# Graph attention over 128 graphs: h split in SBUF and turned by DMA, another order on ScalarE, value banks of their own, and another prologue

**Trace summary.** How to read it: one execution, slowest core, us unless ns; L and a number is a source line. 1 busy time by engine, 2 the same in 40 slices (tenths; PEclk the granted TensorE clock), 3 DMA queues, 4 the chain that set the end, 5 groups by cost and what they waited for, 6 DMA issues and landing times.

```text
span 1090.0 us, 29075 instructions
## 1 busy us (share of the span) xinstructions
PE 1010.0 (93%) x9032; PEld 556.0 (51%) x9032; DVE 877.2 (80%) x1747; ACT 768.9 (71%) x2373; POOL 506.7 (46%) x1036
## 2 busy tenths in 40 slices
PE   1899999999999999999999999999999999999985
PEld 0345555555555555555555555555555555555542
DVE  3578888888888888888888888888888888888774
ACT  1477777777777777777777777777777777777663
POOL 2354454554445445445454544544545454454331
PEclk9999999999999999999999999999999999999998
DMA  4024544444444344444444444444444444443344
GB/s 147 16 61 92 102 106 96 102 101 101 100 96 111 89 94 111 96 101 102 100 102 95 107 92 96 111 91 100 102 100 105 98 104 96 94 111 83 76 84 99
DMA packets 257292, 105.49 MB, mean 97 GB/s; under 512 B 222961, under 2 KB 257266, under 8 KB 257266
## 3 DMA queue, kind: packets, MB, share of 16 engines
q1 hardware_dynamic: 257266, 105.16, 42.7%
HBM read 29.63 MB, written 25.17 MB: 50 GB/s over the span
## 4 chain that ended last, share of the span: by engine, by line
DVE 33%; PE 25%; ACT 22%; issue 16%; DVEq 1%; DMA 1%; SPq 0%; POOL 0%; ACTq 0%; POOLq 0%
ACT s L456 15%; PE ps_qk L266 14%; DVE s L624 13%; PE ps_r L266 11%; DVE neg_max L638 9%; ACT k_hi L435 6%; DVE y L589 3%; DVE v_lo L682 2%; DVE k_lo L601 2%; ACT q_hi L435 2%; DVE ht_lo L693 2%; DVE q_lo L601 2%; DVEq L159 1%; DMA x_in<-in_x 1%; DVE ct_lo L662 1%
## 5 line engine op out<-in xcount | busy, mean ns | idle before, releaser
L793 POOL TENSOR_TENSOR s<-s,inv_sums 128x384 f32<-128x384 f32 x256 | 206.8, 828 | 485.3 <-DVE inv_sums L613 485.2
L456 ACT ACTIVATE s<-s,neg_max 128x128 f32<-128x128 f32 x768 | 297.6, 389 | 102.0 <-DVE neg_max L638 101.8
L601 DVE SCALAR_TENSOR_TENSOR k_lo<-ps_qk,qk_bias,k_hi 128x512 f16<-128x512 f32 x96 | 72.1, 751 | 109.2 <-ACT k_hi L435 109.1
L266 PE MATMUL ps_r<-w_hi_f,ct_hi 128*128 128x384 f16 x384 | 127.1, 331 | 20.1 <-DVE ct_lo L662 19.8
L624 DVE SCALAR_TENSOR_TENSOR s<-ps_s,unscale,mask 128x384 f32<-128x384 f32 x256 | 145.1, 609 | 0.0
L456 ACT ACTIVATION_READ_ACCUMULATOR s<-s,neg_max 128x1 f32 x768 | 143.5, 187 | 0.0
L477 ACT ACTIVATE parts<-s 128x768 f16<-128x768 f32 x128 | 107.3, 839 | 41.8 <-POOL s L793 41.8
L785 POOL TENSOR_TENSOR x_bias<-x_in,out_bias 128x384 f32<-128x384 f32 x128 | 128.1, 1000 | 10.1
L435 ACT ACTIVATE k_hi<-ps_qk,qk_bias 128x512 f16<-128x512 f32 x96 | 65.3, 680 | 91.4 <-PE ps_qk L266 91.4
L638 DVE TENSOR_REDUCE neg_max<-s 128x6 f32<-128x768 f32 x128 | 122.0, 953 | 9.2
L266 PE MATMUL ps_r<-w_hi_f,ct_lo 128*128 128x384 f16 x384 | 126.9, 330 | 0.0
(11 more groups left out here) (90 smaller groups left out, 2297.3 us busy)
## 6 DMA issues: line engine op xcount, KB each, us to landing
x_in<-in_x SPq DMA_DIRECT2D x128, 192.0 KB, 2.4
out<-y SPq DMA_DIRECT2D x128, 192.0 KB, 2.1
adj_in<-in_adj SPq DMA_DIRECT2D x32, 64.0 KB, 2.6
pt<-parts SPq DMA_TRANSPOSE x128, 3.7
w_raw_q<-in_L_gnn_Wq SPq DMA_DIRECT2D x1, 576.0 KB, 4.1
w_raw_v<-in_L_gnn_Wv SPq DMA_DIRECT2D x1, 576.0 KB, 5.7
w_raw_k<-in_L_gnn_Wk SPq DMA_DIRECT2D x1, 576.0 KB, 6.7
w_raw_f<-in_L_gnn_Wf SPq DMA_DIRECT2D x1, 576.0 KB, 8.0
```

What stands on the lines that cost most here:

```text
L266: last = mm(psum, parts_a[a](i), parts_b[b](i), start=n == 0, stop=n == len(todo) - 1)
L456: last = activation(s[:, b, hd, :], s[:, b, hd, :], ACT.Exp, bias=neg_max[:, b, hd:hd + 1], accum_out=sums[:, b, hd:hd + 1])
L601: nc.vector.scalar_tensor_tensor(out=lower, in0=ps_qk[tile % 2][:, :], scalar=qk_bias[:, which, pair:pair + 1], in1=upper, op0=ALU.add, op ...
L793: nc.gpsimd.tensor_tensor(s[:, b, half, :], s[:, b, half, :], inv_sums[:, b, half].unsqueeze(2).to_broadcast([128, PAIRS, NODES]), ALU.mul ...
```

**Timings so far.**

| what | value |
|---|---|
| median of three runs | 1088.64 us (1088.31 to 1094.57) |
| profiled execution | 1092.14 us, its span 1090.0 us, granted clock 0.993 |
| PE busy | 1010.0 us, 93% of the span |
| DVE busy | 877.2 us, 80% |
| ACT busy | 768.9 us, 71% |
| POOL busy | 506.7 us, 46% |
| DMA queue q1 | 42.7% of 16 engines |
| chain that ended last | DVE 33%, PE 25%, ACT 22%, issue 16% |

**Reference program.**

```python
h = jnp.maximum(_layernorm(x, axis=-1), 0.0)
q = _heads(h @ Wq + bq); k = _heads(h @ Wk + bk); v = _heads(h @ Wv + bv)
scores = jnp.einsum('bhqd,bhkd->bhqk', q, k) / np.sqrt(HEAD_SIZE)
bias = jnp.where(graph_mask, 0.0, NEG)[:, None]
probs = jax.nn.softmax(scores + bias, axis=-1)
ctx = jnp.einsum('bhqk,bhkd->bhqd', probs, v)
x = x + (ctx.transpose(0, 2, 1, 3).reshape(B, S, H) @ Wf + bf)
```

**Change tried.**

- **h is split before it is turned.** ACT copies the upper part of h in SBUF (`h_parts[:, b, 0]`) right behind h itself; POOL subtracts it to get the lower part (`h_parts[:, b, 1]`, new `lower_h`); one DMA transpose of both parts (`turn_h`, six 128x128 blocks) writes `ht`. PE's three transposes in each slot, `ps_t`, ACT's `ht_hi` and DVE's `ht_lo` go.
- **ACT's order**: the first q/k tile and `ct_hi` are copied between the first three exponentials and the last three. DVE follows: first lower q/k, then `ct_lo`, then the second reciprocals; the statistics go ahead of the residual.
- **Value banks**: `ps_v0`, `ps_v1` take the value tiles; the waits on `y_ready` and `v_ready` that the shared banks needed go.
- **POOL's order**: factors, mask, `lower_h`, `x_bias` (one graph further ahead, XB = 4), normalised halves. SP has the new transposes: behind the load of x, or, in the first slot of a group, behind the store.
- **Prologue**: no all-reduce on POOL. PE transposes the largest values, DVE takes their maximum and makes a diagonal, a small matmul spreads it. The weight f comes first, the output bias is partly a loaded row on all partitions, x of graphs 3 to 7 is issued without a wait, and q is split ahead of v.

```diff
-XB = 3
+XB = 4
...
-        ht_hi = sb("ht_hi", [128, 2, KT, COLS], F16)
-        ht_lo = sb("ht_lo", [128, 2, KT, COLS], F16)
+        h_parts = sb("h_parts", [128, 2, 2, FEAT], F16)
+        ht = sb("ht", [128, 2, 2 * KT, COLS], F16)
...
-        ps_t = ps("ps_t", [128, 512])
+        ps_v = [ps(f"ps_v{i}", [128, 512]) for i in range(2)]
...
+            def turn_h(t, k):
+                if not valid(t + TURN):
+                    return
+                u, b = t + TURN, (k + TURN) % 2
+                pu, ju = group_of(u, k + TURN)
+                if isinstance(t, int):
+                    wait(sp, h_lo_ready, u + 1)
+                    if ju == 0:
+                        wait(sp, v_ps, t + GROUP)
+                sp.dma_start_transpose(ht[:, pu, :, ju * NODES:(ju + 1) * NODES],
+                                       h_parts[:, b, :, :].rearrange("p a f -> p (a f)")).then_inc(h_turned[b], 16)
...
+                if k % GROUP != 0:
+                    turn_h(t, k)
                 if valid(t - LATE):
...
+                if k % GROUP == 0:
+                    turn_h(t, k)
                 if valid(t - 1):
...
+            def weights(t):
+                if t == -5:
+                    pe.wait_ge(largest_ready, 1)
+                    nc.tensor.transpose(ps_s[0:4, 1, 0:128], largest[:, :], ident[:, :]).then_inc(largest_ps, 1)
+                if t == -4:
+                    pe.wait_ge(diagonal_ready, 1)
+                    mm(ps_s[:, 1, 128:132], ones[0:4, :], diagonal[:, :], start=True, stop=True).then_inc(power_ps, 1)
+                    output_bias()
...
-                    if not two and project:
-                        wait(pe, v_ready, done)
                     wait(pe, y_ready, u)
...
-                        wait(pe, ht_hi_ready, done + GROUP)
-                        wait(pe, ht_lo_ready, done + GROUP)
-                    if two and tile == tiles[0]:
-                        wait(pe, v_ready, done)
-                    else:
-                        wait(pe, qk_out, 2 * done - (0 if two else 1))
+                        for b in range(2):
+                            wait(pe, h_turned[b], 8 * (done + 2) + 16)
+                    wait(pe, qk_out, 2 * done - ((2 if tile == tiles[0] else 0) if two else 1))
...
-                    if two:
-                        wait(pe, y_ready, t - 2)
...
-                        psum = ps_r[:, 0:FEAT]
-                    else:
-                        wait(pe, qk_out, 2 * done)
-                        psum = ps_qk[1 - tiles[0] % 2][:, 0:FEAT]
+                    wait(pe, v_ready, done - 1)
...
-                for n in "vqkf":
+                for n in "qvkf":
...
+                    u, b = t + NORM, (k + NORM) % 2
+                    if not valid(u):
+                        return
+                    act.wait_ge(h_ready, u + 1)
+                    wait(act, h_turned[b], 8 * (u - b))
+                    activation(h_parts[:, b, 0, :], h[:, b, :], ACT.Copy).then_inc(h_hi_ready, 1)
...
                     exponentials(0)
-                    exponentials(1)
                     qk_tile(tiles[0])
                     context()
+                    exponentials(1)
                     v_tile()
...
                     lower_probs()
-                    lower_h()
+                    spread()
                     residual()
-                    spread()
...
                     reciprocals(0)
+                    qk_lower(PROJECTED[j][0])
                     mean_and_variance()
+                    lower_context()
                     reciprocals(1)
-                    qk_lower(PROJECTED[j][0])
-                    lower_context()
                     lower_v()
...
-                if t == -5:
-                    pool.wait_ge(scale_step, 6)
-                    nc.gpsimd.partition_all_reduce(largest_all[:, :], largest[:, :], 128, RMAX
-                                                   ).then_inc(largest_ready, 1)
...
+                def lower_h():
+                    u, b = t + NORM, (k + NORM) % 2
+                    if not valid(u):
+                        return
+                    wait(pool, h_hi_ready, u + 1)
+                    nc.gpsimd.tensor_tensor(h_parts[:, b, 1, :], h[:, b, :], h_parts[:, b, 0, :], ALU.subtract
+                                            ).then_inc(h_lo_ready, 1)
...
+                factors()
+                mask_of_next()
+                lower_h()
+                biased_x()
+                normalised(0)
+                normalised(1)
```

More of the change, by code:

```diff
@@ L123, in graph_attention @@
         h_ready = sem("h_ready")
-        ht_ps = sem("ht_ps")
-        ht_hi_ready = sem("ht_hi_ready")
-        ht_lo_ready = sem("ht_lo_ready")
+        h_hi_ready = sem("h_hi_ready")
+        h_lo_ready = sem("h_lo_ready")
+        h_turned = [sem(f"h_turned{i}") for i in range(2)]
         qk_ps = sem("qk_ps")
@@ L219, in weights, with load_x @@
                             sp.dma_start(qk_bias[:, i, :], column(b)).then_inc(b_loaded, 16)
[L220 to L223, removed]
+                    sp.dma_start(bf_rows[:, :], bf.rearrange("(a n) -> a n", a=1).to_broadcast([128, FEAT])
+                                 ).then_inc(bf_loaded, 16)
+                    for u in range(4, RING):
+                        load_x(u)
+            def turn_h(t, k):
[9 more added lines that the diff above has]
+                                       h_parts[:, b, :, :].rearrange("p a f -> p (a f)")).then_inc(h_turned[b], 16)
+            def load_x(u):
+                sp.dma_start(x_in[:, u, :], x_rows[:, u:u + 1, :].rearrange("n g f -> n (g f)")
+                             ).then_inc(x_loaded[u], 16)
             def slot(t, k):
@@ L231, in slot @@
                                  ).then_inc(adj_loaded[at], 16)
-                if valid(t + LOAD):
+                if valid(t + LOAD) and not (isinstance(t, int) and 3 <= t + LOAD < RING):
                     u, r = t + LOAD, (k + LOAD) % RING
@@ L296, in scores @@
                         wait(pe, ob_ready, 1)
+                        wait(pe, unscale_ready, 3)
                     for pair in range(PAIRS):
@@ L377, in context @@
                     last.then_inc(ct_ps, 1)
-                def transposed_h():
-                    u = t + TURN
-                    if not valid(u):
-                        return
-                    wait(pe, h_ready, u + 1)
-                    wait(pe, ht_lo_ready, u)
-                    for i in range(KT):
-                        last = nc.tensor.transpose(ps_t[:, i * 128:(i + 1) * 128],
-                                                   h[:, (k + TURN) % 2, i * 128:(i + 1) * 128], ident[:, :])
-                    last.then_inc(ht_ps, 1)
                 scores(t, k)
-                transposed_h()
                 projection(t - 3)
-                if start:
-                    output_bias()
                 qk_tile(tiles[0])
@@ L400, in slot @@
                     qk_tile(tiles[1])
-            slots(pe, slot)
+            slots(pe, slot, weights)
         @block.scalar
@@ L425, in slot @@
                 project = valid(t + GROUP)
+                start = isinstance(t, int) and t == -GROUP
                 def qk_tile(tile):
@@ L434, in qk_tile @@
                         wait(act, scores_ps, t)
+                    if start:
+                        wait(act, unscale_ready, 3)
                     activation((q_hi, k_hi)[which][:, 1 - p, pair, :], ps_qk[tile % 2][:, :], ACT.Identity,
```

173 lines of the change are left out of this document (85 added, 88 removed).

**Estimate beforehand.** A ring of waits through DVE and ACT, closed by PE, bounds the kernel. Sixty pairs from 16.06 to 14.75 give 79 us, prologue 16, end 4: 99 off the median 1088.64 makes 990, range 968 to 1035.

**Outcome.** New time over old: 0.9192, so faster.

The changed kernel takes 1001.87 us (median of 4 runs, 1000.85 to 1003.23) against 1088.62 (median of 4, 1088.31 to 1094.57). The ratio is 0.9192, 95% interval 0.9159 to 0.9225. The profiled execution took 1000.85 us, its span is 999.0, at a granted clock of 0.991.

The account below looks back on a forecast made before the run.

Parts of the forecast that it names:

- The ring: Loop of waits through DVE and ACT, closed by PE: bounds the kernel at 16.06 us a pair of slots, 14.61 after.
- the 0.3 that would have spoken against it: Sign of a wrong prediction: PE's projection waits for `ct_lo` by more than 0.3 us.
- the two floors: Shortest pair of slots after the change: 14.52 us by PE's own work, 14.61 by the ring through DVE and ACT.
- All sixty pairs alike: Slots 2 to 122: each of 60 pairs falls from 16.06 to 14.75 us, 79 us in all.
- a sign of being wrong: After the change, contexts on PE waiting for `pt` would show the prediction wrong; no size given.
- The collision on the ring: One-tile slots: POOL's `lower_h` meets DVE's lower probabilities, which take 1.05 to 1.3; price 0.1 to 0.2 us a pair.
- POOL goes twice: Rival: DVE's subtraction waits behind both `lower_h` and `x_bias`, about 15.9 us a pair, time 1059; chance 0.08.
- POOL and ACT's ring: Rival: exponentials, copies, POOL's steps and h, 13.98 us a pair, become 15.0 through hand-overs, time 1005; chance 0.12.
- Prologue: Start of the kernel: weights' split at 21.1 instead of 32.41, fewer waits and transposes; 16 us gained, between 8 and 20.
- End: Slots 123 to 127: `ct_lo` comes up to 1.08 us earlier in each; 4 us gained, between 0 and 6.
- Transposes of h: SP, one more DMA issue per slot: about 0.75 us each, with slack for the probabilities' transpose queued behind.
- PE's busy time: Whole kernel, sign in the profile after: PE's busy time falls by about 80 us and its share rises.

Follow-up runs that it names:

- the ring not cut: Changed kernel with the old order of ACT and DVE put back (six exponentials ahead of the two copies): 1060.62 us, ratio 0.973.
- PE not relieved: Kernel before with only the new order of ACT and DVE, PE keeping its transposes and shared value banks: 1069.65 us, ratio 0.9819.
- the kernel with both orders: Changed kernel with POOL's loop order x_bias, first normalised half, lower_h, second half, and prologue loads issued behind the h transposes: 994.57 us, ratio 0.9123.
- The kernel with POOL's other order: Changed kernel with POOL's loop order x_bias, first normalised half, lower_h, second half, SP's x loads waiting for lower_h: 996.61 us, ratio 0.9146.

**Why the prediction was right, and where its sizes were off.**

The time lay 11.9 us above the 990 that was named, inside the range. Of these, 8 are in the sum (99 predicted, 91.0 of span measured) and 4 in the base: the profiled execution of before lay 3.5 above the median, as the prediction said, and the one of after 1.0 below its own, so that a difference of spans is not quite one of medians.

- **The ring is the bound, and the new order cuts it.** Right for the kernel before. The kernels with parts of the change show it from both sides: the ring not cut is 15.77 a pair, PE not relieved 15.72, both done 14.805 (14.755 in the loop). PE's idle time ahead of the projection is 0.18 and 0.26 in the loop's rows, under the 0.3 that would have spoken against it.
- **Which of the two floors is the higher.** The prediction had PE's at 14.52 and the ring's at 14.61 behind the change. Where no collision is left, PE's is the one that shows. PE's timeline of the kernel with `lower_h` and `x_bias` on one column, contexts and projections of two pairs:

```profile
473.65 0.25 PE L405 MATMUL ps_c<-pt,v_hi 128*64 128x128 f16 x2
...
484.95 0.34 PE L301 MATMUL ps_r<-w_hi_f,ct_hi 128*128 128x384 f16 x1 [0.18 <-DVE ct_lo L688]
...
488.46 0.25 PE L405 MATMUL ps_c<-pt,v_hi 128*64 128x128 f16 x2
...
499.52 0.34 PE L301 MATMUL ps_r<-w_hi_f,ct_hi 128*128 128x384 f16 x1
...
503.03 0.25 PE L405 MATMUL ps_c<-pt,v_hi 128*64 128x128 f16 x2
```

  From 488.46 to 503.03 PE has no wait, and the pair takes 14.57: that is PE's own row of work, and the ring is no longer than that. In three of the four lengths (14.57, 14.57, 14.64) the timeline marks no wait of PE. The fourth, 14.81, is the one in which the hardware loop begins again; PE waits there for `ct_lo`, and why wasn't tried. The 14.52 was low for the same 0.37: with the 0.25 of four pairs it would have been 14.64. So the forecast of 14.75 a pair stands on a floor that was too low by 0.05, a ring whose 14.61 no run shows, and a price for collisions whose reading was wrong (below). That these came out at 14.755 is in part luck.
- **All sixty pairs alike.** This was the mis-sized term of the loop: 75.3 instead of 79. The first five pairs of after sum to 77.07 us, 3.3 more than five of 14.755. Contexts wait for `pt` there (1.79 at slot 2, then 0.82 and 0.77), which the prediction had named as a sign of being wrong; from slot 9 to slot 116 no such wait is marked. In the kernel with both orders the first five still take 16.01, 15.17, 15.15, 14.65 and 15.17, so neither of these orders is the reason. What would smooth the start wasn't tried, and its cause stays open.
- **The collision on the ring.** Right in place and sign: one-tile slots, 1.12 to 1.42 where 1.05 to 1.3 was named. The price of 0.1 to 0.2 a pair was right too (0.105), but it came from a wrong reading: a third of the overlap, by the ratio of one row. The rows of after and of two experiments give six overlaps from 0.31 to 0.85, and DVE loses each less 0.13 to 0.14. All 59 overlaps of more than 0.14 in the trace of after give 0.13 to 0.14, too. It is a full hold, as the rule of the Trainium skill (SBUF — State Buffer, "Who interferes with whom") has it, less a constant at the end of POOL's row. The pair pays less than DVE loses: 0.24 on the mean in the one-tile slots of after (1.19 against 0.95, from the page's mean of 1.07), of which 0.105 arrives.
- **POOL goes twice.** Failed, as forecast: DVE's subtraction comes in between `lower_h` and `x_bias`, and it is `x_bias` that waits, 0.72. The prediction counted the rule of the Trainium skill (SBUF — State Buffer, "Who interferes with whom") for this rival, but by the order of issue, which that rule goes by, DVE's subtraction (485.67) comes ahead of `x_bias` (485.94), and the rows have it so.
- **POOL and ACT's ring.** It would have shown as a pair of 15.0. The kernel with POOL's other order keeps all of POOL's and ACT's work and takes 14.65 in the loop, most of its pairs at PE's floor, so this ring wasn't the bound.
- **Prologue.** 16 predicted, 14.5 measured. The step that failed is the start of the split: the chain of POOL and ACT was counted, but not that ACT's upper h waits for the transpose of the buffer's last user, which stood on SP behind loads. With those moved, the row stands at 21.12, and the context of slot 2 is 17.5 earlier than before.
- **End.** 4 predicted, 1.2 measured. Behind slot 122 PE's waits for `ct_lo` fell from 10.6 us to 7.0, by about what was predicted, but its waits for `pt` rose from 3.2 to 5.9. The timeline of PE:

```profile
966.57 0.34 PE L301 MATMUL ps_r<-w_hi_f,ct_hi 128*128 128x384 f16 x1 [1.92 <-DVE ct_lo L688]
971.05 0.25 PE L405 MATMUL ps_c<-pt,v_hi 128*64 128x128 f16 x2 [2.85 <-DMA pt<-parts]
...
981.31 0.25 PE L405 MATMUL ps_c<-pt,v_hi 128*64 128x128 f16 x2 [1.59 <-DMA pt<-parts]
```

  That the chain through `pt` took over there is read from these waits and wasn't tried.
- **Transposes of h.** Their issue took mostly 1.21 on SP (up to 1.95) instead of 0.75. Issuing them twice cost nothing in the loop that shows.
- **PE's busy time** fell by 62, not by 80. The 80 was the gain of the pairs, and half of that gain is waits, which never were busy time; 128 slots by the 0.38 of the transposes are 49. The other 13 weren't traced to their rows.

**What to carry to other kernels.**

A busy engine at 93% can lie beside a ring that is as long; then each part of a change gives little alone, and the parts have to be priced together. A floor is worked out from waits taken over all kinds of slots, not from those of one. Two operations that exclude each other cost what the path loses, not what they lose: move the collision to a slot with slack before trying to remove it, and look at what moves up when one of them is made shorter. A step of a prologue that reuses a buffer waits for the last reader, so a transfer that reads it belongs ahead of loads that nobody needs yet.

**What the runs showed of the hardware.**

That POOL and DVE exclude each other here went both ways, which the kernel before had not shown: `x_bias` takes 1.72 instead of 1.00 when DVE's subtraction of two SBUF inputs is under way, and ends 0.87 behind it each time; DVE's subtraction takes up to 1.66 instead of 0.95 when an operation of POOL is. The Trainium skill (SBUF — State Buffer, "Who interferes with whom") says that the order of issue decides who is held, and these rows agree. What they add is that the one which is second ends as if it had started 0.13 to 0.14 ahead of the recorded end of the first. Whether the first lets go that early, or a recorded row begins and ends a little off the work itself, no run here shows.
